# Expert layers of a hybrid transformer kernel: two-half front, slot tables from one-hot products, rows scattered per pair, new memory layout

**Profiler page.** One profiled execution on the slowest core, in us unless ns is written; L12 is line 12 of the kernel. 1 busy time (PEld: TensorE's weight loads), 2 busy tenths in 40 slices (PEclk: granted clock), 3 DMA queues, 4 the chain that ended last, 5 costly groups with the idle time before them and its releaser, 6 DMA issues.

```text
span 920.8 us, 13113 instructions
## 1 busy us (share of the span) xinstructions
PE 758.9 (82%) x4488; PEld 458.6 (50%) x4490; DVE 543.7 (59%) x1442; ACT 312.4 (34%) x809; POOL 253.4 (28%) x263
## 2 busy tenths in 40 slices
PE   6779999999999998999894689059999987936960
PEld 3346665656565665678752246034454535423530
DVE  5468787878787877331277274454554424944643
ACT  2335555555555555320021130011455441302200
POOL 1333332323333333000033506641100000343174
PEclk9889999999999999999987599566899978976995
DMA  7001000100000000004940223200000001012243
GB/s 291 0 1 58 1 0 1 57 0 0 0 23 0 0 0 1 1 1 170 389 149 18 86 77 92 80 17 1 2 1 1 1 1 47 0 46 76 79 122 92
DMA packets 18817, 45.61 MB, mean 50 GB/s; under 512 B 4432, under 2 KB 13008, under 8 KB 18384
## 3 DMA queue, kind: packets, MB, share of 16 engines
q1 hardware_dynamic: 13872, 31.72, 9.3%
q0 software_dynamic: 4896, 13.24, 4.9%
HBM read 37.29 MB, written 7.34 MB: 48 GB/s over the span
## 4 chain that ended last, share of the span: by engine, by line
PE 62%; DVE 16%; issue 6%; POOL 5%; another core or an unknown queue 5%; DMA 3%; ACT 3%; POOLq 0%; DVEq 0%; ACTq 0%
PE ps L1160 9%; PE ps L1113 8%; PE ps L1177 7%; PE ps L1127 6%; PE ps L1137 5%; PE ps L1292 4%; PE ps L1256 4%; DVE prod L1010 3%; POOL xg L521 3%; DVE b_qk L909 2%; PE ps L1365 2%; DVE x_res L1072 2%; PE ps L1553 2%; DMA xg<-y_rows,slot_of 2%
## 5 line engine op out<-in xcount | busy, mean ns | idle before, releaser
L1113 PE MATMUL ps<-w_qkv_a,xnT 128*128 (+2 forms) x256 | 94.5, 515 | 7.1 <-ACT nq L571 6.4
L839 DVE TENSOR_REDUCE negmax<-ps 128x1 f32<-128x512 f32 (+3 forms) x128 | 56.9, 486 | 64.4 <-PE ps L1163 64.4
L1160 PE MATMUL ps<-kT,qT 128*128 128x512 f32 (+3 forms) x256 | 89.8, 473 | 1.6 <-DVE qT L805 1.0
L521 POOL DMA_INDIRECT xg<-y_rows,slot_of x64 | 64.7, 1011 | 87.1 <-DMA y_rows<-turn 65.0
L466 POOL TENSOR_TENSOR hrs<-hve,half 128x5 f32<-128x5 f32 x32 | 38.7, 1209 | 157.7 <-DVE hneg L820 157.7
L909 DVE TENSOR_REDUCE b_qk<-ps 128x2 f32<-128x1024 f32 (+1 forms) x64 | 49.9, 820 | 49.7 <-PE ps L1297 49.7
L1177 PE MATMUL ps<-pT,vA 128*128 128x512 f32 (+3 forms) x256 | 75.9, 439 | 0.0
L1113 PEld LDWEIGHTS ps<-w_qkv_a,xnT 128*128 128x128 f32 x256 | 49.0, 201 | 43.7 <-issue 35.3
L589 ACT ACTIVATE probs<-ps,negmax 128x512 f32<-128x512 f32 (+3 forms) x128 | 67.0, 561 | 10.3 <-DVE negmax L839 10.3
L446 POOL TENSOR_TENSOR ln_rs<-ln_ve,half 128x4 f32<-128x4 f32 x8 | 8.4, 1054 | 217.4 <-DVE ln_ve L717 217.4
L460 POOL TENSOR_TENSOR ma<-nq,rotA 128x512 f32<-128x512 f32 x32 | 44.8, 1401 | 80.9 <-ACT nq L571 80.9
(11 more groups left out here) (160 smaller groups left out, 1421.3 us busy)
## 6 DMA issues: line engine op xcount, KB each, us to landing
w_down<-in_w_down SPq DMA_DIRECT2D x1, 4096.0 KB, 14.1
y_rows<-turn SPq DMA_DIRECT2D x32, 128.0 KB, 1.7
w_qkv_a<-in_w_qkv SPq DMA_DIRECT2D x4, 768.0 KB, 5.5
w_gate<-in_w_gate SPq DMA_DIRECT2D x4, 512.0 KB, 3.4
w_o<-in_w_o SPq DMA_DIRECT2D x1, 2048.0 KB, 12.6
xn_rows<-xn SPq DMA_DIRECT2D x2, 1024.0 KB, 9.6
x_res<-in_x SPq DMA_DIRECT2D x2, 512.0 KB, 5.9
xg<-y_rows,slot_of POOLq DMA_INDIRECT x64
```

The source lines that it names most:

```text
L521: pool.indirect_dma_start(out=gath[:, n % 2, j], out_offset=None, in_=y_dram, in_offset=bass.IndirectOffsetOnAxis(ap=slot_of[:, j, n:n + 1 ...
L839: op = dve.tensor_reduce(negmax[:, kp, i4:i4 + 1], wide[:, at:at + (i4 + 1) * P], AX, ALU.max, negate=True)
L1113: mm = pe.matmul(dst, xnT[:, k, col:col + P], w, start=(k == 0), stop=(k == KT - 1))
L1160: pe.matmul(wide[:, at:at + (i4 + 1) * P], qT[:, st, h, i4 * P:(i4 + 1) * P], kT[:, st, 0:(i4 + 1) * P], start=True, stop=False)
```

**Timings so far.**

- Median of 3 runs: 924.58 us (923.45 to 926.03)
- Profiled execution: 922.67 us, span 920.8 us
- Busy: PE / DVE / ACT / POOL: 758.9 / 543.7 / 312.4 / 253.4 us
- Mean granted TensorE clock: 0.895 of full speed
- DMA: 45.61 MB, mean 50 GB/s

**Computes.**

```python
logits = flat @ router_w.T                       # 64 experts
scores = softmax(logits)
_, topk_idx = top_k(logits + router_bias, 4)
topk_w = scores at topk_idx, divided by their sum
# pairs (token, j) in order of expert; the place of a pair within its expert is pos
slot = where(pos < 32, pos, 32)                  # capacity 32, the rest is dropped
xg = flat[tok_table]                             # 64 experts x 32 slots
y = down(silu(gate(xg)) * up(xg))
out = zeros.at[tok_table].add(y * w_table)       # weighted, 4 pairs a token
out = out + shared experts (hidden 512, silu, all tokens)
```

**Patch.** Expert layers only; the second attention and the loop over groups keep their matmuls. What differs:

- The front works on half b = 0 (tiles 0 to 3), then b = 1, with buffers for each. In layer 0, TensorE does `project_out(4)` to `(7)` between the first half's steps, VectorE the `add_output` of them; `hidden(0)` waits until all x is added, as it uses their banks and the hidden buffer lies over `w_o` and `oT`.
- No marks. Group and place inside the group (`code`) are taken from the expert index; per pair two small one-hots, `found` (128 slots) and `id_rows` (three values x 16 groups, bf16), whose products over all pairs (`slot_ids`, 16 matmuls by 48 columns for each half) give `token_of` and `row_of`. `slot_shares` does the same with the share of each pair, cut into three bf16 parts, and gives `share_of`. All shares are now worked out before the loop.
- VectorE multiplies a group's result by `share_of` as it leaves PSUM, into `xg`; POOL scatters its 128 rows by `row_of` to `z_rows` (one row for each pair, 4 MB); dropped pairs keep zeros, and unused slots lie out of bounds and are not written. SP clears `z_rows` ahead of each layer.
- Tail: SP loads the four rows of each token of a tile by one plain DMA (512 KB, four tiles in flight), POOL adds two halves, VectorE adds the rest and adds to x (`mix`). All eight hidden pieces are ahead of the loop; four are multiplied on POOL, four on VectorE (`late`).
- Constants and shared weights are loaded at the start; memory is laid out anew, so that `w_gateup` lies over the first attention's weights, and the front's buffers over its kT, vA, pT and probs.

The diff, cut to its core:

```diff
 # SP
+            for tile, name in ((wr, "w_router"), (rbias, "rbias"), ...
+                sp.dma_start(tile[:], t[name]).then_inc(ld_sh, 16)
+            sp.dma_start(z_dram.rearrange("(r p) d -> p r d", p=P),
+                         t["nought"].unsqueeze(1).broadcast_to([P, NT * TOPK, D])).then_inc(cleared, 16)
...
-                for g in range(GROUPS):
-                    sp.wait_ge(yg_done, l * GROUPS + g + 1)
-                    sp.dma_start(y_dram[g * P:(g + 1) * P, :], yg[:, g % 2]).then_inc(y_out[g % 2], 16)
+                sp.wait_ge(z_out, (l + 1) * GROUPS * 16)
+                for n in range(NT):
+                    if n >= ST:
+                        sp.wait_ge(x_added, (2 * l + 1) * NT + n - ST + 1)
+                    sp.dma_start(rows[:, n % ST], z_dram[n * TOPK * P:(n + 1) * TOPK * P].rearrange("(j p) d -> p j d", p=P)) \
+                        .then_inc(rows_in[n % ST], 16)
 # POOL
-                for n in range(NT):
...
-                    for j in range(TOPK):
-                        pool.indirect_dma_start(
-                            out=gath[:, n % 2, j], out_offset=None, in_=y_dram,
+                for g in range(GROUPS):
+                    pool.wait_ge(yg_done, l * GROUPS + g + 1)
+                    pool.indirect_dma_start(
+                        out=z_dram, out_offset=bass.IndirectOffsetOnAxis(ap=row_of[:, g:g + 1], axis=0),
+                        in_=xg[:, g], in_offset=None,
+                        bounds_check=N * TOPK - 1, oob_is_err=False).then_inc(z_out, 16)
+                    pool.tensor_tensor(at[:, 0:2 * D], at[:, 0:2 * D], at[:, 2 * D:4 * D], ALU.add).then_inc(halved, 1)
 # DVE
-                    dve.tensor_tensor(mark[n % 3], count[:, n].unsqueeze(2).broadcast_to([P, E, CAP]),
-                                      near[:].unsqueeze(1).broadcast_to([P, E, CAP]), ALU.is_equal).then_inc(marked, 1)
+                        dve.tensor_tensor(found[b][:, at], iota_slot[:].unsqueeze(1).broadcast_to([P, TOPK, P]),
+                                          code[:, at].unsqueeze(2).broadcast_to([P, TOPK, P]), ALU.is_equal).then_inc(coded, 1)
...
                 if l == 0:
+                    ln_apply(1, 0)
+                    add_output(4)
+                    choose(0)
+                    add_output(5)
+                    find(0)
+                    add_output(6)
+                    shares(0)
+                    add_output(7)
+                    ln_apply(1, 1)
+                    choose(1)
+                    find(1)
+                else:
+                    ln_apply(3, 0)
+                    choose(0)
+                    ln_apply(3, 1)
+                    find(0)
+                    choose(1)
+                    find(1)
+                late(4)
+                late(5)
...
+                if l > 0:
+                    shares(0)
+                shares(1)
+                late(6)
+                late(7)
...
-                        dve.tensor_copy(yg[:, g % 2], ps[:, 6 + g % 2, 0:D]).then_inc(yg_done, 1)
+                        dve.tensor_scalar(xg[:, g], ps[:, 6 + g % 2, 0:D], share_of[:, g:g + 1], None, ALU.mult).then_inc(yg_done, 1)
...
+                    dve.tensor_tensor(x[:, n], x[:, n], ps[:, n % 4, 0:D], ALU.add).then_inc(sd_add, 1)
+                    if n >= ST:
+                        mix(n - ST)
+                for n in range(ST, NT):
+                    mix(n)
 # PE, layer 0 and layer 1
+                    project_out(4)
+                    turn_xn(1, 0)
+                    project_out(5)
+                    router(0)
+                    project_out(6)
+                    positions(0)
+                    project_out(7)
+                    slot_ids(0)
+                    pe.wait_ge(x_added, NT)
+                    hidden(0)
+                    turn_xn(1, 1)
+                    hidden(1)
+                    router(1)
+                else:
+                    turn_xn(3, 0)
+                    router(0)
+                    turn_xn(3, 1)
+                    hidden(0)
+                    positions(0)
+                    router(1)
+                    slot_ids(0)
+                    hidden(1)
+                hidden(2)
+                hidden(3)
+                positions(1)
+                hidden(4)
+                hidden(5)
+                slot_ids(1)
+                hidden(6)
+                slot_shares(0)
+                slot_shares(1)
+                hidden(7)
```

More of the change, by code:

```diff
@@ L156, in program @@
+        sh0 = sb("share_rows0", [P, PAIRS, 3, GROUPS], BF16, low)
         top = sb("top", [P, NT, 8], F32, low)
         topi = sb("topi", [P, NT, 8], U32, low)
[L158 to L164, removed]
@@ L873, in _ @@
             steps(dve, step)
-            for n in range(ST - 1, NT):
-                add_output(n)
+            add_output(ST - 1)
             def small_heads():
@@ L1484, in experts, with router @@
-                mm.then_inc(r_mm, 1)
-                def hidden_mm(c):
-                    for bank, w in ((c % 2, wsg), (2 + c % 2, wsu)):
+                def router(b):
+                    pe.wait_ge(xnT_ready, (2 * l + 1) * NT // 2 + (b + 1) * ST // 2)
+                    for n in range(ST):
+                        for k in range(KT):
+                            mm = pe.matmul(ps[:, ROUTE_BANK[b], n * E:(n + 1) * E],
+                                           xnT[:, k, (b * ST + n) * P:(b * ST + n + 1) * P], wr[:, k],
+                                           start=(k == 0), stop=(k == KT - 1))
+                    mm.then_inc(r_mm, 1)
@@ new lines, in positions @@
+                def positions(b):
+                    pe.wait_ge(chosen_done, 2 * l + b + 1)
+                    pe.wait_ge(ex_done, (2 * l + b + 1) * ST)
+                    at, mine = ps[:, ROUTE_BANK[b], ST * E:2 * ST * E], chosen[:, b * ST:(b + 1) * ST]
+                    pe.matmul(at, tri[:], mine.rearrange("p n e -> p (n e)"), start=True, stop=False)
+                    if b == 1:
+                        for n in range(ST):
+                            pe.matmul(at.rearrange("p (n e) -> p n e", e=E), ones[:], chosen[:, n:n + 1].broadcast_to([P, ST, E]),
+                                      start=False, stop=False)
+                    for d in range(1, ST):
+                        mm = pe.matmul(at[:, d * E:], ones[:], mine[:, 0:ST - d].rearrange("p n e -> p (n e)"),
+                                       start=False, stop=(d == ST - 1))
+                    mm.then_inc(pos_mm, 1)
@@ new lines, in slot_ids @@
+                def slot_ids(b):
+                    at = ps[:, ID_BANK, 0:3 * GROUPS]
+                    if b == 0:
+                        pe.matmul(at, identb[:], unfilled[:], start=True, stop=False)
+                    for n in range(ST):
+                        pe.wait_ge(coded, (2 * l + b) * ST + n + 1)
+                        for q in range(n * TOPK, (n + 1) * TOPK):
+                            mm = pe.matmul(at, found[b][:, q], id_rows[b][:, q].rearrange("p v g -> p (v g)"),
+                                           start=False, stop=(b == B - 1 and q == PAIRS - 1))
+                    if b == B - 1:
+                        mm.then_inc(id_mm, 1)
@@ new lines, in slot_shares @@
+                def slot_shares(b):
+                    at = ps[:, ID_BANK, 3 * GROUPS:6 * GROUPS]
+                    pe.wait_ge(rows_ready, l + 1)
+                    pe.wait_ge(shared_out, 2 * l + b + 1)
+                    for q in range(PAIRS):
+                        mm = pe.matmul(at, found[b][:, q], share_rows[b][:, q].rearrange("p v g -> p (v g)"),
+                                       start=(b == 0 and q == 0), stop=(b == B - 1 and q == PAIRS - 1))
+                    if b == B - 1:
+                        mm.then_inc(share_mm, 1)
```

490 lines of the change are left out of this document (256 added, 234 removed).

**Forecast.** Bounds: VectorE-busy front, loop stalled until POOL's gathers are out, tails bound by POOL's issue. Terms 6.3 + 33.4 - 7 + 30.3 - 4 = 59 us, so 922.7 - 59 = 864 us; range 846 to 886, forecast itself 852 to 875.

**Effect.** Faster: a run takes 5.8% less time than it did.

The changed kernel takes 862.89 us (median of 4 runs, 861.76 to 866.92). The kernel before, on the same chip, took 924.02 us; the ratio is 0.942, 95% interval 0.929 to 0.954. The forecast was 864.0 us. The profiled execution took 861.76 us with a span of 859.9, so 60.9 us of span are gone (sum forecast: 59).

A forecast was written before the change was run, and what follows sets the result against it.

The forecast's parts named there:

- loop end, layer 1: First expert layer: token_of 4.8 us earlier, and the loop over groups ends at 543 instead of 549.3, 6.3 us gained.
- tail, layer 1: After the first layer's loop: x complete in 22 us (bounds 19 to 30) instead of 55.4, 33.4 us gained.
- loop end, layer 2: Second expert layer: no projection covers the front, so the loop ends at 873 against 866.0, 7 us lost.
- tail, layer 2: After the second layer's loop: x complete in 22 us instead of 52.3, 30.3 us gained.
- starved by scatters: Both loops: scatters make other engines' instruction blocks late, charged 2 us a layer, 4 in all; bounds nothing and 8 a layer.
- +5 us: First layer's front: TensorE at half clock through hidden(0), the transposes and part of hidden(1), costing 5 us.
- The lower bound for bf16 operands: VectorE in the fronts: 1.12 ns per element counted; for bf16 operands possibly as little as half.
- TensorE gets going 1 us after the last gather, plus 25.7 us: First layer's loop: TensorE resumes 1 us after the last gather, then 25.7 us, ending the loop at 543 to 544.
- Two of the signs that the prediction named: Tail and whole kernel: fails if 512 KB loads land slower than 3.5 us; VectorE's busy time down some 35 us.
- Rival A, starved loops: Both loops: scatters starve instruction streams or wait for VectorE, 8 to 14 us per layer, not 2; 882 us; chance 0.17.
- Rival B, a quicker front: Both fronts: bf16 operations at half price, clock held up, 5 to 10 us per layer; 848 us; chance 0.15.
- Rival C, dear scatters: Both layers: a scatter costs POOL far more than a gather's 1.3 us; 3.8 us cancels the gain; chance 0.03.

The follow-up runs named there:

- the held-back: Changed kernel, from the seventh gather on each waits until the group five before is turned: 876.15 us; with hidden(7) also ahead of the share matmuls: 869.89 us.
- the spaced ones: Changed kernel with small POOL fills behind each token gather but a layer's last: two fills 872.45 us (ratio 0.952), one fill 859.36 us (0.939).

**Why the prediction was right, and where its terms were off.**

The total came out 1.1 us from the forecast. The main mechanism, the tails without POOL's gathers, was right. That the sum is so close is luck: single terms were off by up to 6.8 us, and errors of both signs cancel.

| term | forecast | measured |
|---|---|---|
| loop end, layer 1 | 6.3 | 8.9 |
| tail, layer 1 | 33.4 | 26.6 |
| loop end, layer 2 | -7 | -3.9 |
| tail, layer 2 | 30.3 | 27.4 |
| starved by scatters | -4 | none found |
| start, attention b, end | 0 | 2.2 + 1.9 - 2.3 |
| sum | 59 | 60.8 (span: 60.9) |

**Front, layer 1: right in kind, 7.9 us too slow.** `token_of` is 12.7 us earlier against the attention's end, not 4.8. The wait of TensorE for the last add was right (4.86 for 5.5). Three stretches make up the 7.9 us. `hidden(0)` began 37.0 us after the attention's last matmul, 1.3 earlier than walked. From there to the end of router(1) passed 11.2 us instead of 15.9: the term that failed is "+5 us" for half clock through hidden(0), the transposes and part of hidden(1), which measured 1.6, since the engine was back at full clock four matmuls later; and a router half took 1.89 us instead of 2.4. From router(1) to `token_of` VectorE took 15.5 us instead of 17.5. The lower bound for bf16 operands did not come true for one-hot tables (1.23 us for 1024 elements), though an add of bf16 alone, 512 elements in 0.43 us, was cheaper than the 0.57 counted.

**Loop, layer 1.** The step "TensorE gets going 1 us after the last gather, plus 25.7 us" would give 534.3 from the gather at 507.6; it was 538.1. At 509.5 no group had had its down product, and the first two ran at half clock (1.08 us for eight down matmuls, 0.64 later). So 3.8 of the 7.9 us were lost again. The forecast had taken 543 where this step gave 544, and 8.9 arrived instead of 6.3.

**Layer 2.** The order of steps was right: `token_of` at 47.0 us (forecast 48.4, before 45.2), TensorE waiting for the second half, both `shares` behind it. Again half clock cost less: 1.5 us for the first piece. The loop began at 64.6 rather than 69, and then met the gathers' wait (5.3 us on VectorE before 801.45), for which the forecast had "all rows there"; it ended at 98.8, not 102.

**Tails: mechanism right, 6.8 and 2.9 us too short.** Layer 1, from the loop's end at 538.1, in the chain of waits of the changed kernel:

```profile
540.47 2.31 DMA z_rows<-xg,row_of
542.80 3.86 DMA rows<-z_rows
...
546.73 1.28 POOL rows L557
...
557.80 1.14 POOL ln_rs L481
558.95 1.25 POOL rows L557
```

z is written 4.7 us after the loop (forecast 3.8), because the last scatters are 1.3 us apart and the sixteenth was issued at 540.47. The first load landed in 3.9 us (3.5), the next three 1.4 to 1.5 us apart (1.8). Tile 3 was mixed at 18.7 us (15.5): VectorE's adds beside POOL's took 1.38 instead of 0.42, three times. From there it took 10.1 us instead of 6.5, and this is what the walk left out. VectorE spent 3.6 of the 10.1 us on the adds themselves, 3.2 on the moments, aggregate and normalising of the next norm, 2.0 on two adds that lasted longer beside POOL's, and stood 1.3. The last is the price of POOL's order: its queue holds `ln_power` ahead of the last three half adds, and it waits for the norm's aggregate until 557.80, while the rows of the first of the three had landed at 556.62. Layer 2 has none of this and took 7.2 us from tile 3 on, 24.9 in all; there the last load took 4.9 us instead of 3.5, and POOL's half add 1.3 instead of 1.7.

Two of the signs that the prediction named went against it. It was to fail if loads of 512 KB landed slower than 3.5 us, and they did, 4.4 in the median; the plain loads still beat the gathers by far. And VectorE's busy time fell by 26.0 us (543.7 to 517.7), not by some 35.

What the prediction weighed as a lock, VectorE's adds held up beside POOL's, is borne out in its direction: 0.43 us alone and 1.38 beside POOL answer to the 0.69 and 1.64 of the earlier trace rows. But taking POOL out of the tail gave 1.4 and 1.1 us only, since its adds then cost VectorE 0.68 us each: the hold-up was a small part of the tail's length.

**Rival A, starved loops:** its numbers did not come (the loop's pitch stayed at 1.77 us), and scatters moved out of the loop freed nothing in it. Something like its mechanism is there, though: beside the loop, indirect DMAs back to back go with long waits of the other engines, gathers (the changed kernel) and scatters (the held-back and the spaced ones) alike, and the waits moved when the back-to-back run was moved. In the changed kernel scatters follow the loop's pace, which spares it. **Rival B, a quicker front:** part of it happened, 7.9 us in layer 1, of which 3.4 by way of the clock, and the loop took half back. **Rival C, dear scatters:** a scatter every 1.29 us at the closest (0.98 busy), not every 3.8.

What stays open: what the engines lack in those waits. The trace names "remote" or an unknown queue, ScalarE has its operand, and the 16 matmuls that came in four pieces had nothing in the program to wait for; that instructions arrive late fits this. Against it stands the trace's record of instruction transfers (DMA queues 8 and 14): it has none between 486.9 and 513.6 us in the changed kernel, around waits that ended at 502.4 and 509.5, and none between 522.6 and 541.9 with the gathers spaced by two fills, around the wait that ended at 533.9. Whether that record is complete is not known, and no run changed the instruction stream itself. Nor does a run tell the issuing on POOL from the traffic that it makes, and the sixteen scatters behind the loop, back to back too, held nobody up. The Trainium skill ("Runtime: NRT & Kernel Launch", Instruction fetch mechanics) says that refills are mostly hidden; if that is what these waits are, here they were not, with 6.1 us in the changed kernel and 7.6 with spaced gathers.

**What to carry to other kernels.**

Price indirect DMAs by where they stand, not by their number. Behind the loop, 32 gathers a layer were 42 us of issue on POOL, and plain loads in their place made the tails 19.9 and 18.1 us shorter. Between the groups of a loop of 1.77 us pitch, 16 scatters cost nothing that shows, and the same 16 behind it 18.6 us. Before you slow down a run of indirect DMAs beside a loop, look at what queues up behind it: two fills a gather (0.8 us more) moved the wait to the scatters and made the kernel slower (ratio 0.952 against 0.937 and 0.942); one fill (0.16 us more) made the waits shorter, but a gain in the total is not shown. Walk each engine's own queue to the end of the stage, and count the next stage's work that stands in it: the norm took 3.2 us of VectorE in the tail of layer 1, and its small instruction on POOL held a half add back by 2.3 us.

**What the runs showed of the hardware.**

- Beside the loop, indirect DMAs issued 1.29 to 1.30 us apart went with waits of TensorE, ScalarE and VectorE of up to 7.6 us, whether they read or wrote; at 1.77 or 2.08 us apart the loop kept its pace of a group every 1.77 us; at 1.46 the largest wait was 3.2 us instead of 6.6. The last long wait ended between 0.3 us before and 2.0 us after the last DMA of the run; others ended in the middle. Not every run does it: beside sixteen scatters 1.29 us apart, behind the loop, 64 matmuls took 14.1 us, as in the changed kernel.
- A scatter of 128 rows of 1 KB is 0.98 us of POOL, a gather 1.00, and the next follows after 0.30. A plain load of 512 KB in 1 KB rows took 3.9 us first in line, 4.4 in the median.
- TensorE at half clock after a pause of 4.9 us was back after four matmuls (3.48 us, then 1.88), and after 6.8 us after some twelve (1.97 and 3.33, then 1.88).
- On VectorE in bf16: a one-hot table of 1024 elements took 1.23 us, an add of 512 elements 0.43, of 256 elements 0.29.
